# Local attention: narrower copies of values and probabilities, 64-column tiles, and the keys' four head masks in one GpSimd product

**Trace summary.** How to read it: one execution, slowest core, us unless ns; L and a number is a source line. 1 busy time by engine, 2 the same in 40 slices (tenths; PEclk the granted TensorE clock), 3 DMA queues, 4 the chain that set the end, 5 groups by cost and what they waited for, 6 DMA issues and landing times.

```text
span 2708.7 us, 116794 instructions
## 1 busy us (share of the span) xinstructions
PE 2552.3 (94%) x53185; PEld 1711.1 (63%) x53185; DVE 2294.7 (85%) x2880; ACT 2121.5 (78%) x3927; POOL 709.0 (26%) x682
## 2 busy tenths in 40 slices
PE   4899999999878999999999999999999999999987
PEld 3455555555433777667677676776776767767757
DVE  5799999999647889889889898899888988988943
ACT  4588888888742888888888888888888888888872
POOL 0466666666400201202112112021021120220200
PEclk6899999999987999999999999999999999999987
DMA  4000000000066010110101101101011011010003
GB/s 104 7 20 20 26 20 20 26 20 26 19 253 189 3 27 3 27 27 3 27 3 27 27 3 27 27 3 27 7 24 27 3 27 27 3 27 3 3 2 97
DMA packets 92802, 85.82 MB, mean 32 GB/s; under 512 B 61109, under 2 KB 82198, under 8 KB 91286
## 3 DMA queue, kind: packets, MB, share of 16 engines
q1 hardware_dynamic: 92085, 78.29, 11.0%
q10 hardware_dynamic: 224, 0.07, 0.0%
HBM read 39.60 MB, written 32.11 MB: 26 GB/s over the span
## 4 chain that ended last, share of the span: by engine, by line
PE 83%; DVE 8%; ACT 5%; issue 2%; SPq 1%; DMA 1%; POOL 0%; POOLq 0%; DVEq 0%; ACTq 0%
PE ps L1729 20%; PE ps L1700 19%; PE ps L1746 19%; PE ps L1523 3%; DVE arena L1193 3%; DVE arena L1306 3%; PE ps L1810 2%; PE ps L1542 2%; PE ps L1515 2%; PE ps L1533 2%; PE ps L1554 2%; PE ps L1765 1%; ACT arena L775 1%; PE ps L1570 1%; PE ps L1593 1%
## 5 line engine op out<-in xcount | busy, mean ns | idle before, releaser
L1306 DVE TENSOR_REDUCE arena<-ps 128x2 f32<-128x896 f32 (+1 forms) x1408 | 1488.9, 1083 | 171.5 <-PE ps L1700 168.1
L946 ACT ACTIVATE arena<-ps 128x512 f32<-128x512 f32 (+1 forms) x2464 | 1353.4, 596 | 270.4 <-PE ps L1729 253.1
L1729 PE MATMUL ps<-arena 97*32 97x512 f16 x9408 | 1055.8, 381 | 1.1 <-ACT arena L924 0.9
L1746 PE MATMUL ps<-arena 128*32 128x128 f32 x19200 | 1021.8, 273 | 2.1 <-issue 2.1
L1700 PE MATMUL ps<-arena 96*32 96x448 f16 x10976 | 875.6, 357 | 16.9 <-DVE arena L1295 8.9
L1746 PEld LDWEIGHTS ps<-arena 128*32 128x32 f32 x19200 | 668.4, 110 | 223.4 <-issue 3.3
L1700 PEld LDWEIGHTS ps<-arena 96*32 96x32 f16 x10976 | 347.6, 97 | 205.3 <-DVE arena L1306 101.4
L657 POOL TENSOR_TENSOR tok<-arena,tok 128x128 f32<-128x128 f32 (+1 forms) x112 | 47.9, 428 | 1555.4 <-DVE arena L1331 1555.4
L1729 PEld LDWEIGHTS ps<-arena 97*32 97x32 f16 x9408 | 343.3, 95 | 22.5 <-ACT arena L946 4.2
L602 POOL TENSOR_TENSOR arena<-arena 113x784 f32<-113x784 f32 x128 | 192.5, 1504 | 156.6 <-DVE arena L1169 156.6
L597 POOL TENSOR_TENSOR arena<-arena 113x784 f32<-113x784 f32 x128 | 192.5, 1504 | 87.0 <-DVE arena L1158 87.0
(11 more groups left out here) (194 smaller groups left out, 2527.4 us busy)
## 6 DMA issues: line engine op xcount, KB each, us to landing
arena<-qk_scratch SPq DMA_DIRECT2D x96, 196.0 KB, 4.0
qk_scratch<-arena SPq DMA_DIRECT2D x16, 512.0 KB, 4.4
arena<-ximg SPq DMA_DIRECT2D x16, 400.0 KB, 7.4
arena<-in_x SPq DMA_DIRECT2D x4, 1568.0 KB, 11.3
xa_scratch<-arena SPq DMA_DIRECT2D x32, 196.0 KB, 1.9
res_scratch<-arena SPq DMA_DIRECT2D x32, 196.0 KB, 2.0
arena<-xa_scratch SPq DMA_DIRECT2D x4, 1568.0 KB, 8.1
arena<-res_scratch SPq DMA_DIRECT2D x4, 1568.0 KB, 11.0
```

Of the source, the lines that this page charges most:

```text
L946: act.activation(pk[0:rows, k % DEPTH, QC * m:QC * m + n], ps[0:rows, w % SB, 0:n], ACT.Exp, scale=float(C) ** -0.5).then_inc(att["exp"], 1)
L1306: dve.tensor_reduce(mxp[0:rows, p, 2 * u:2 * u + k], ps[0:rows, at_:at_ + k, 0:KN], AX_X, ALU.max)\
L1729: last = pe.matmul(ps[r:r + 32, bank, 0:QC], k2[p][0:97, T * t + r:T * t + r + 32], q2[p][0:97, QC * c:QC * c + QC], start=True, stop=True)
L1746: last = pe.matmul(ps[C * g:C * (g + 1), AVB, 0:T], vf[p][:, t, :], pk[:, x % DEPTH, at_ + T * g:at_ + T * (g + 1)], start=(t == 0), stop= ...
```

**Timings so far.**

| what | value |
|---|---|
| median of three runs | 2706.61 us (2706.37 to 2708.57) |
| the profiled execution's own time, its span | 2710.5 us, 2708.7 us |
| PE busy over the span | 2552.3 us (94%) |
| DVE busy | 2294.7 us (85%) |
| ACT busy | 2121.5 us (78%) |
| POOL (GpSimd) busy | 709.0 us (26%) |
| granted TensorE clock, mean | 0.968 |
| `keys`, `values_copy`: executions | 32 chunks; 128 units |

**Reference program.**

```python
h = _ln(x)                                   # (the input is group-normalised before)
h = roll(h, (3, 3)); h -> (B*8*8 windows, L=49, C=32)
q, k, v = split(h @ qkv_w.T + qkv_b, 3)      # four heads of 8 channels each
scores = einsum('nhqd,nhkd->nhqk', q, k) / sqrt(8) + bias[None]
attn = softmax(scores, axis=-1)
o = einsum('nhqk,nhkd->nhqd', attn, v) -> (.., L, C)
o = o @ out_w.T + out_b
h2 = _ln(o)
x = x + (gelu(h2 @ mlp_w1.T + mlp_b1) @ mlp_w2.T + mlp_b2)
t = x + attention(_ln(x))                    # global attention, untouched
t = t + moe(_ln(t))                          # untouched
```

**Modification.** Four things are altered, all in the windowed attention.

- `keys`: VectorE made four masked and biased copies `kz[:, h, :]` from PSUM. Now VectorE writes one biased copy `kf`, and GpSimd makes the four heads' copies by one product (128 x 1568 elements) with the masks, placed in its order between `probabilities(2)` and `probabilities(3)`.
- `values_copy`: 113 x 256 elements in place of 113 x 512; the zero halves are cleared once, at the start.
- `probs_a`, `probs_b` (ScalarE): 128 x 392 elements in place of 128 x 452.
- `hidden_pair`, `center_sum`, `project_queries`, `project_keys` (TensorE): each matmul with 128 columns of weights is split in two of 64.

```diff
             def values_copy(u):
 
-                dve.tensor_tensor(vs[0:113, u % 2, :].rearrange("p (m a c) -> p m a c", a=2, c=C),
-                                  ps[0:113, VB_, 0:2 * GB * C].rearrange("p (m a c) -> p m a c", a=1, c=C)
-                                  .broadcast_to([113, 2 * GB, 2, C]),
-                                  cv("vhead", 113).rearrange("p (m a c) -> p m a c", m=1, a=2)
-                                  .broadcast_to([113, 2 * GB, 2, C]), ALU.mult).then_inc(conv["vcopy"], 1)
+                dve.tensor_tensor(vs[0:113, u % 2, :].rearrange("p (m c) -> p m c", c=C)[:, :, 0:C // 2],
+                                  ps[0:113, VB_, 0:2 * GB * C].rearrange("p (m c) -> p m c", c=C // 2),
+                                  cv("vhalf", 113).rearrange("p (m c) -> p m c", m=1)
+                                  .broadcast_to([113, 4 * GB, C // 2]), ALU.mult).then_inc(conv["vcopy"], 1)
...
             def keys(n):
 
-                for h in range(NH):
-                    last = dve.tensor_scalar(kz[:, h, :], ps[:, ZB, 0:CT], cv("head4")[:, h:h + 1],
-                                             bv[:, BKH + h:BKH + h + 1], ALU.mult, ALU.add)
-                last.then_inc(conv["kz"], 1)
+                dve.tensor_scalar(kf[:, :], ps[:, ZB, 0:CT], bv[:, BK:BK + 1], None, ALU.add).then_inc(conv["kf"], 1)
...
+            def head_keys(n):
+
+                pool.tensor_tensor(kz[:, :, :], kf[:, :].rearrange("p (h n) -> p h n", h=1).broadcast_to([128, NH, CT]),
+                                   cv("head4").rearrange("p (h n) -> p h n", n=1).broadcast_to([128, NH, CT]), ALU.mult)\
+                    .then_inc(conv["kz"], 1)
...
                     probabilities(2)
+                if on(k + 3):
+                    pool.wait_ge(conv["kf"], k + 4)
+                    pool.wait_ge(conv["score"], 4 * k + 12)
+                    head_keys(k + 3)
+                if on(k + 2):
                     pool.wait_ge(conv["rsum"], 4 * k + 12)
                     probabilities(3)
...
-                act.activation(pt[:, u % 2, 0:4 * 113].rearrange("p (n q) -> p n q", q=113),
-                               ps[:, PT_, :].rearrange("p (n q) -> p n q", q=128)[:, :, 0:113], ACT.Copy)\
+                act.activation(pt[:, u % 2, 0:8 * L].rearrange("p (n w q) -> p n w q", w=2, q=L),
+                               ps[:, PT_, :].rearrange("p (n w q) -> p n w q", w=2, q=64)[:, :, :, 0:L], ACT.Copy)\
                    .then_inc(conv["pcopy_a"], 1)
...
             def project_keys(n):
 
-                pe.matmul(ps[:, ZB, 0:CT], wp[:, 128:256], xn[:, n % 2, :], start=True, stop=True).then_inc(conv["qk"], 1)
+                for h in range(2):
+                    last = pe.matmul(ps[64 * h:64 * h + 64, ZB, 0:CT], wp[:, 128 + 64 * h:192 + 64 * h], xn[:, n % 2, :],
+                                     start=True, stop=True)
+                last.then_inc(conv["qk"], 1)
...
@@ in VectorE's order, at the end of an iteration
                     dve.wait_ge(conv["qk"], 2 * k + 8)
+                    if on(k + 2):
+                        dve.wait_ge(conv["kz"], k + 3)
                     keys(k + 3)
```

More of the change, by code:

```diff
@@ L59 @@
 _at = 0
-for _n, _w in (("ident", 128), ("negident", 128), ("center", 128), ("mean", 128), ("vhead", 2 * C), ("blk4", GB),
-               ("head4", NH), ("even2", 2), ("blk8", PB), ("vmix", 128), ("one", 8), ("eps", 1)):
+for _n, _w in (("ident", 128), ("negident", 128), ("center", 128), ("mean", 128), ("blk4", GB),
+               ("head4", NH), ("vhalf", 2 * HD), ("even2", 2), ("blk8", PB), ("vmix", 128), ("one", 8), ("eps", 1)):
     CONST[_n] = (_at, _w)
@@ L80, in shape_constants @@
     put("center", np.eye(128) - same / C)
-    pair, ch = np.meshgrid(np.arange(2), np.arange(C), indexing="ij")
-    put("vhead", (ch // HD).reshape(1, -1) == 2 * pair.reshape(1, -1) + p[:, None] // 64)
+    put("vhalf", np.arange(2 * HD)[None, :] // HD == p[:, None] // 64)
     put("blk4", p[:, None] // C == np.arange(GB)[None, :])
@@ L174, in conv_attention_moe @@
         mx = carve(4 * GB * NH).rearrange("p (i n) -> p i n", i=4)
-        pt = carve(2 * 8 * 113).rearrange("p (i n) -> p i n", i=2)
-        vs = carve(2 * GB * 128).rearrange("p (i n) -> p i n", i=2)
+        pt = carve(2 * 8 * 2 * L).rearrange("p (i n) -> p i n", i=2)
         oc = carve(CT)
@@ L181, in conv_attention_moe @@
         rt = carve(CT)
-        assert at[0] >= 4 * GB * SP * C
+        at[0] = max(at[0], 4 * GB * SP * C)
+        vs = carve(2 * GB * 128).rearrange("p (i n) -> p i n", i=2)
         pr = carve(2 * GB * NH * 64).rearrange("p (i n) -> p i n", i=2)
+        kf = carve(CT)
         cg = carve(G * 128).rearrange("p (g n) -> p g n", g=G)
@@ L261, in conv_attention_moe @@
         conv = {n: sem("conv_" + n) for n in (
-            "qk", "qz", "kz", "score", "vprod", "bias", "max", "sub", "exp", "sum", "rsum", "prob", "ptrans", "pcopy_a",
+            "qk", "qz", "kf", "kz", "score", "vprod", "bias", "max", "sub", "exp", "sum", "rsum", "prob", "ptrans", "pcopy_a",
             "pcopy_b", "vcopy", "av", "oc", "hid", "gelu", "y", "t1", "rt", "stored")}
@@ L583, in _ @@
             pool.memset(pr[:, :, :], 0.0).then_inc(s_clear, 1)
-            pool.wait_ge(s_clear, 6)
+            for i in range(2):
+                pool.memset(vs[:, i, :].rearrange("p (m c) -> p m c", c=C)[:, :, C // 2:C], 0.0).then_inc(s_clear, 1)
+            pool.wait_ge(s_clear, 8)
             for g in range(G):
@@ L789, in probs_a @@
             def probs_a(u):
-                act.activation(pt[:, u % 2, 0:4 * 113].rearrange("p (n q) -> p n q", q=113),
-                               ps[:, PT_, :].rearrange("p (n q) -> p n q", q=128)[:, :, 0:113], ACT.Copy)\
+                act.activation(pt[:, u % 2, 0:8 * L].rearrange("p (n w q) -> p n w q", w=2, q=L),
+                               ps[:, PT_, :].rearrange("p (n w q) -> p n w q", w=2, q=64)[:, :, :, 0:L], ACT.Copy)\
                    .then_inc(conv["pcopy_a"], 1)
             def probs_b(u):
-                act.activation(pt[:, u % 2, 4 * 113:8 * 113].rearrange("p (n q) -> p n q", q=113),
-                               ps[:, PT_ + 1, :].rearrange("p (n q) -> p n q", q=128)[:, :, 0:113], ACT.Copy)\
+                act.activation(pt[:, u % 2, 8 * L:16 * L].rearrange("p (n w q) -> p n w q", w=2, q=L),
+                               ps[:, PT_ + 1, :].rearrange("p (n w q) -> p n w q", w=2, q=64)[:, :, :, 0:L], ACT.Copy)\
                    .then_inc(conv["pcopy_b"], 1)
@@ L1507, in _ @@
             pe.wait_ge(s_vec, VS_STAGE0)
-            pe.wait_ge(s_clear, 5)
+            pe.wait_ge(s_clear, 8)
             pe.wait_ge(s_xh, G)
@@ L1551, in weighted_values @@
                             w = 2 * (u % 2) + hf
-                            s_ = 256 * hf + 64 * j + C * pair
-                            q = 113 * (2 * j + pair) + 64 * hf
+                            s_ = 256 * hf + 64 * j + C // 2 * pair
+                            q = L * (2 * (2 * j + pair) + hf)
                             last = pe.matmul(ps[C * j:C * (j + 1), VB_, 2 * GB * C + L * w:2 * GB * C + L * (w + 1)],
@@ L1569, in hidden_pair @@
                     r = slice(64 * i, 64 * i + 64)
-                    pe.matmul(ps[:, (XB, YB)[i], 0:CT], w1f[r, 2 * i + j // 2, :], xn2[r, :], start=True, stop=True)\
-                      .then_inc(conv["hid"], 1)
+                    for h in range(2):
+                        o = slice(64 * h, 64 * h + 64)
+                        last = pe.matmul(ps[o, (XB, YB)[i], 0:CT], w1f[r, 2 * i + j // 2, o], xn2[r, :], start=True, stop=True)
+                    last.then_inc(conv["hid"], 1)
             def mlp_out(places):
@@ L1587, in center_sum @@
             def center_sum(n):
-                pe.matmul(ps[:, YB, 0:CT], cv("center"), t1[:, :], start=True, stop=True).then_inc(ln[2]["center"], 1)
+                for h in range(2):
+                    o = slice(64 * h, 64 * h + 64)
+                    last = pe.matmul(ps[o, YB, 0:CT], cv("center")[:, o], t1[:, :], start=True, stop=True)
+                last.then_inc(ln[2]["center"], 1)
             def project_queries(n):
-                pe.matmul(ps[:, YB, 0:CT], wp[:, 0:128], xn[:, n % 2, :], start=True, stop=True).then_inc(conv["qk"], 1)
+                for h in range(2):
+                    last = pe.matmul(ps[64 * h:64 * h + 64, YB, 0:CT], wp[:, 64 * h:64 * h + 64], xn[:, n % 2, :],
+                                     start=True, stop=True)
+                last.then_inc(conv["qk"], 1)
             def project_keys(n):
-                pe.matmul(ps[:, ZB, 0:CT], wp[:, 128:256], xn[:, n % 2, :], start=True, stop=True).then_inc(conv["qk"], 1)
+                for h in range(2):
+                    last = pe.matmul(ps[64 * h:64 * h + 64, ZB, 0:CT], wp[:, 128 + 64 * h:192 + 64 * h], xn[:, n % 2, :],
+                                     start=True, stop=True)
+                last.then_inc(conv["qk"], 1)
```

**Forecast.** The prediction took TensorE's own order, in a ring with the masked keys, to set the pace at 20.04 us a chunk. Keys 1.25 us later less 0.2 us gained, over 32 chunks, made 34 us slower: 2738 us, range 2718 to 2754.

**Effect.** The edit cost 0.85% of the run time.

| | kernel before | changed kernel |
|---|---|---|
| median | 2706.72 us (4 runs, 2706.37 to 2708.57) | 2730.10 us (4 runs, 2728.34 to 2731.78) |
| the profiled execution's own time, its span | 2710.5 us, 2708.7 us | 2729.2 us, 2727.4 us |
| granted TensorE clock, mean | 0.968 | 0.969 |

The change makes the kernel 23.4 us slower: a ratio of 1.0085, 95% interval 1.0067 to 1.0102. The forecast was 2738 us, 2718 to 2754 us.

What follows compares the result with a forecast made beforehand.

Steps and rivals of the forecast that it cites:

- TensorE's order sets the pace, and time taken off VectorE buys nothing: Windowed attention: 1.85 us of keys and roughly 1.1 us of value copies leave VectorE per chunk; TensorE cannot use that.
- The product takes 3.0 us, the way from the start of the keys to the next scores 3.75 us in place of 2.5: Keys to scores(0): VectorE copy 0.65, GpSimd product 3.0, two hand-overs 0.1 us; 1.25 us longer, with nothing on TensorE filling it.
- GpSimd is free about when the copy ends: Before the product: probabilities(2) on GpSimd, 417.96 to 419.46 us before the change, ends about when VectorE's key copy ends.
- A little is taken back where VectorE's slack starts GpSimd earlier: End of a chunk: relieved VectorE lets GpSimd start earlier, which lessens the 34 us loss a little; no size given.
- The 64-column halves and the shorter ScalarE copies give 0.2 us a chunk: TensorE and ScalarE: halves run side by side, about as long as full matmuls; with shorter copies, 0.2 us a chunk gained.
- Net 1.05 us x 32 chunks = 34 us: All 32 chunks: the keys' way 1.25 us longer, 0.2 us gained elsewhere, so the kernel is 34 us slower.
- The way to the other side: a product under 1.9 us makes the kernel faster: GpSimd done in under 1.9 us: keys no later than before, kernel about 2699 us; chance of over 0.2% faster 0.10.

**Why the prediction was right, and which of its terms were mis-sized.**

The main cause of the outcome is the masked product of the keys on GpSimd. It takes 2.80 us a chunk, and in the changed kernel it lies on the chain that sets the pace: first scores of a chunk, later steps on TensorE, ScalarE and VectorE up to the sums of the third unit, that unit's probabilities on GpSimd, the product, first scores of the next chunk. TensorE stands still for 1.36 us a chunk until the product is done. With the keys put back to VectorE alone, and everything else of the change kept, the kernel took 2682.4 us against 2730.1 us. So the keys' way over GpSimd costs 47.7 us; the rest of the change gives 24.3 us back, and 23.4 us remain. With the product halved, and all its waits and hand-overs kept, the kernel took 2685.7 us.

- **TensorE's order sets the pace, and time taken off VectorE buys nothing.** Right for the kernel before: with the narrow copies alone it took 2707.4 us, against 2708.4 us for the kernel before in the same comparison, at the same 20.04 us a chunk. After the change it holds only in part. The chain of waits then runs through ScalarE, VectorE and GpSimd to the product, and TensorE, 89% busy, waits there for GpSimd.

- **The product takes 3.0 us, the way from the start of the keys to the next scores 3.75 us in place of 2.5.** Right in kind and a little off in size. The product took 2.80 us. The way took 3.95 us, because the next step failed; that the product was 0.20 us shorter than allowed took part of this back.

- **GpSimd is free about when the copy ends.** This step failed. The copy ended at 410.81 us and the product started at 411.28 us, 0.47 us later, when the probabilities of the third unit were done. The prediction took GpSimd's times from the kernel before and let TensorE's gain move nothing. But the shorter matmuls brought the projection of the keys forward by about 0.4 us against those probabilities, which depend on sums on VectorE. With the full-width matmuls put back, the copy and the product stood 0.10 us apart and the way was 3.58 us.

- **A little is taken back where VectorE's slack starts GpSimd earlier.** This was worth next to nothing. Counted from the chunk's first scores, the probabilities of the third unit started at 16.83 us in the kernel before, at 16.77 us with VectorE relieved and full-width matmuls, and at 16.40 us in the changed kernel. What brought them forward was the 64-column matmuls (0.37 us), not VectorE's slack (0.06 us).

- **The 64-column halves and the shorter ScalarE copies give 0.2 us a chunk.** This term was mis-sized most. TensorE's part of a chunk, from the first scores to the start of the keys, fell from 17.52 to 16.76 us, by 0.76 us, and the 64-column matmuls carry nearly all of it: with them alone on the kernel before, a chunk took 19.40 us and the kernel 2687.9 us. That the halves run side by side was right: in the centring matmul four instructions of 492 ns fit into 0.83 us. But the prediction compared the duration of a group of narrow matmuls (0.87 us) with that of a full one (0.93 us in the trace), and that is the wrong number. What counts on an engine that works without a pause is the distance from one start to the next, here of value projections, the centring matmul and the next scores. Before, then after the change:

```profile
405.83 0.65 PE L1533 MATMUL ps<-wp,arena 128*49 128x128 f32 x8
406.40 0.93 PE L1589 MATMUL ps<-arena,cst 128*128 128x392 f32 x2
407.26 0.39 PE L1523 MATMUL ps<-arena 64*49 64x196 f32 x4
```

```profile
418.64 0.65 PE L1544 MATMUL ps<-wp,arena 128*49 128x128 f32 x8
419.12 0.83 PE L1604 MATMUL ps<-arena,cst 128*64 128x392 f32 x4
419.88 0.39 PE L1534 MATMUL ps<-arena 64*49 64x196 f32 x4
```

  From the first line's start to the third's it is 1.43 us before and 1.24 us after: 0.19 us for one such place. Half of it is that the halves start earlier behind their neighbour (0.48 us in place of 0.57), half that their successor starts earlier behind them (0.76 us in place of 0.86). Four such places lie in TensorE's part (the projections of queries and keys, the centring matmul, the pair of hidden-layer matmuls behind the first scores) and make the 0.76 us. A fifth, the other hidden pair, lies behind the projection of the keys, where TensorE waits anyway. The Trainium skill ("TensorE: Matmul & The Clock Gate", "LDWEIGHTS") has the time of a weight load grow with its columns, P / 1.2 in ns, 53 ns less for 64 columns than for 128. The trace agrees on the difference for the matmuls split here, with 137 ns for 64 columns and 188 ns for 128, though its loads are longer. That the weight load is the mechanism is not shown; no run separates it.

- **Net 1.05 us x 32 chunks = 34 us.** Measured: 3.95 - 2.52 = 1.43 us lost and 0.76 us gained, 0.67 us net, 21.4 us over 32 chunks. The gain was 0.56 us larger than allowed, the loss 0.18 us larger than forecast, and part of the one error hid behind the other. Within the loss the short product (0.20 us) hid about half of the wait that was left out. So that the time came within 8 us of the forecast is in part luck; that the kernel became slower is not: with the gain at its measured 0.76 us the prediction's own sum gives 0.49 us x 32 = 16 us slower, about 2722 us. With the full-width matmuls put back, and so hardly any gain, the kernel took 2738.9 us, 30.9 us above the run of the kernel before beside it, where the sum without its 0.2 us gives 1.25 us x 32 = 40 us.

- **The way to the other side: a product under 1.9 us makes the kernel faster.** That way exists: a product of 1.49 us gave 2685.7 us, below the 2699 us of the prediction since the gain on TensorE was larger. Where the limit lies was not run. As 1.31 us less of product made a chunk 1.29 us shorter, I estimate it at 2.1 us: 2.80 us less the 0.67 us by which a chunk of the changed kernel is longer than one before.

On the product's length, the Trainium skill ("GPSIMD Engine Reference", "3.1 Elementwise — side-by-side cycle accounting") gives 4497 ns for a `tensor_tensor` addition of 2048 fp32 elements. In proportion to that, 1568 elements would take an estimated 3.4 us; the trace has 2.80 us for this product with a broadcast mask, and the trace decides.

What stays open: what makes the 0.19 us of one place, the weight loads or something else.

**What to carry to other kernels.**

Moving work from a full engine to an idle one pays by where its result is awaited, not by the busy shares: here 1.8 us left VectorE and the 2.5 us of keys, all but hidden, became 3.95 us, of which TensorE stood still for 1.36 us. To price an edit on an engine that works in order and without a pause, take the distance between starts, not the duration of the instruction. And after summing gains and losses, go through the chain once more with the new times: a gain that lets one input arrive earlier is lost where the consumer waits for another. Here over half of the gain of the 64-column matmuls was lost so. With the narrow copies in both kernels, these matmuls are worth 24.9 us where VectorE makes the keys (2707.35 us without them, 2682.44 with them) and 8.8 us where GpSimd does (2738.92 and 2730.10).

**What the runs showed of the hardware.**

- Two matmuls of 64 columns in place of one of 128, with the same moving data, were cheaper by 0.19 us from start to start at the centring matmul (each matmul of 392 f32 columns shows as two instructions), although TensorE had 448 instructions more in all (53,633 for 53,185). On the kernel before, 32 chunks with these matmuls alone gave 20.5 us (2708.4 to 2687.9).
- GpSimd's product of a copy with a broadcast mask took 1493 ns at 128 x 784 and 2802 ns at 128 x 1568, that is 1.67 ns an element and a fixed part of some 0.18 us. An addition of two plain operands took 1023 ns at 128 x 392. That is 2.6 ns an element with the fixed part in it, against 1.9 and 1.8 ns for the two products; with the same 0.18 us taken off, it would be an estimated 2.1 ns against 1.67. Halving the size does pay nearly in full.

```profile
L604 POOL TENSOR_TENSOR arena<-arena,cst 128x1568 f32<-128x1568 f32 x21 | 58.8, 2802 | 0.0
```

```profile
L604 POOL TENSOR_TENSOR arena<-arena,cst 128x784 f32<-128x784 f32 x21 | 31.4, 1493 | 0.0
```
